# One core's four-layer image network: the last layer's experts as one unrolled stream over seven chunks

## The chip, the cores and the metric

The kernel runs on one core of a Trainium2 chip. The metric is device time in microseconds (us) of one execution; a kernel's time is the median of its runs. The core has a matrix engine (TensorE, PE in the rows, its weight loads as PEld), a vector engine (VectorE, DVE), a scalar engine for functions (ScalarE, ACT), GpSimd (POOL) and SyncE (SP), which issues most transfers. Each engine works through its own list of instructions; they wait for each other by semaphores. Matmuls write into PSUM, from which ACT and DVE read.

## The reference

The input is an image of shape (4, 56, 56, 64), and each of four layers adds a mixing part and a feed-forward part to it. The change lies in the last feed-forward part, a mixture of eight experts over the 12,544 tokens of 64 numbers, of which each token uses two:

```python
weights = top_p / top_p.sum(axis=-1, keepdims=True)
...
xn = (xt - mu) * jax.lax.rsqrt(var + LN_EPS)
xe = xn[None, :, :] * ln_g[:, None, :] + ln_b[:, None, :]
h = jax.nn.gelu(jnp.einsum('end,edh->enh', xe, W1) + b1[:, None, :], approximate=False)
y = jnp.einsum('enh,ehd->end', h, W2) + b2[:, None, :]
y_tok = jnp.transpose(y, (1, 0, 2))
sel = jnp.take_along_axis(y_tok, top_idx[:, :, None], axis=1)
out = (weights[:, :, None] * sel).sum(axis=1)
...
t = t + _L3_ffn_ref(_ln_t(t), L3_ffn_Wr, ...)
```

Its hidden width is 256. The sum t + ... is the output.

## The kernel before

The whole image stays in SBUF as `X`: 128 partitions, two halves of tokens interleaved. The layers run one after the other as stages; at the end of a stage all engines meet, ACT clears the semaphores of the stage before (L99), and the next stage starts. The function `gelu_expert_layer` normalizes the tokens into `xT` (channels on partitions, both halves of the tokens in one tile), finds the gates (`gates_T`, zero for the six experts that a token does not use), splits W1 into a high and a low 16-bit part, and then runs the experts. Every expert is computed for every token, and its hidden values are multiplied by the gate.

The tokens are worked in 7 chunks of 896 columns (two halves, so 1,792 tokens), each chunk in 2 sub-chunks of 448 columns, each of those in 16 steps: 8 experts times 2 blocks of 128 hidden units. So a chunk has 32 steps. For step k of a chunk the engines do:

- PE, *up* (L2888): four 16-bit matmuls into `psU[k % 2]`, for two halves of the tokens and two parts of W1.
- ACT, *gelu* (L2929): from `psU` into `act`.
- DVE, *product* (L2961): `act` times the gate into `hid[k % 2]`.
- PE, *down* (L2871): two 32-bit matmuls (four passes in the profile) that add to `psY`; PE issues it two steps later, after the up of step k + 2. The first down of a sub-chunk stands behind the bias matmuls (L2869).
- After every second up, PE spreads the next expert's gate row over all partitions (*broadcast*, L2859, into `psG`), and ACT copies it to `gate` (*spread*, L2914).

Around the 32 steps stands what belongs to a chunk. At its head ACT makes 16-bit high parts of the gates (L2919) and of the two halves of the tokens (L2923), DVE makes the low parts (L2949, L2953), all in the one tile `gs` and the two tiles `xs`; POOL copies the gates to `gt` (L2840). PE waits for all of that, and for the sum of the chunk before, ahead of its first broadcast (L2875 and the four lines behind it). At its end ACT has copied both halves of `psY` to `yc` (L2939), PE turns `yc` back to tokens on partitions with seven transposes into `psU[0]` (L2901), and DVE adds that to `X` (L2965). On PE, ACT, DVE and POOL the seven chunks are a hardware loop (`Fori`), one body in the program that is run seven times; its waits count with a register.

When the stage is over, `store_stage` has SP write the whole of `X` to `out` with two transfers (L3002) and wait for them, while ACT clears the semaphores of the expert stage (L99). Then `last_sets` clears 60 semaphores on SP (L144), and the program ends.

## Time and profile before

| what | value |
|---|---|
| three runs | 3938.62, 3942.55, 3942.08 us; median 3942.08 |
| the profiled execution, its time | 3936.23 us |
| its span in the trace | 3934.2 us |
| busy in the span: PE, DVE, ACT, POOL | 2851.4, 2337.9, 1322.8, 575.0 us |
| one execution of the chunk loop, from up of step 0 to the next chunk's | 74.10 us, of 3934.2 |

The profiled execution took 2 us more than its span, and 5.85 us less than the median of the runs. Busy shares are means over stages that have different limits; for this change only the stretch from about 3391 us to the end counts.

### The profile page before, as it was taken

How to read it: one execution, taken by the hardware profiler on the slowest of the kernel's cores; microseconds unless marked ns; L12 is line 12 of the kernel's file. 1: busy time of each engine (PE TensorE's matmuls, PEld its weight loads, DVE VectorE, ACT ScalarE, POOL GpSimd, SP SyncE). 2: the span in 40 equal slices, each digit the busy share in tenths (PEclk: the TensorE clock that was granted, in tenths of full speed). 3: DMA queues.
4: the chain of work that ended last, by engine and by line, in shares of the span. 5: the costliest groups of instructions: out<-in, count | busy, mean ns of one | idle time of the engine just before them, and what ended most of it. 6: DMA issues, size and time to landing. Idle time of an engine off the chain costs nothing. (4 is left out here: it accounts for less than half of the span.)

```text
span 3934.2 us, 52460 instructions
## 1 busy us (share of the span) xinstructions
PE 2851.4 (72%) x17099; PEld 1469.9 (37%) x17100; DVE 2337.9 (59%) x2782; ACT 1322.8 (34%) x1835; POOL 575.0 (15%) x767
## 2 busy tenths in 40 slices
PE   4399999999947654001999993788857486598997
PEld 3145445454536523000333331566632344222222
DVE  4799888888644645300666665677763705355554
ACT  2211111111024321000555552455633201477775
POOL 0000000000000003875455552100000100000000
PEclk8699999999979975555999996899978797799998
DMA  4600000000020019201000002000000000100001
GB/s 75 138 3 5 2 5 2 5 5 3 5 38 0 0 37 62 69 26 41 25 28 27 28 28 75 12 0 0 0 9 0 14 0 0 28 0 0 0 0 33
DMA packets 157655, 81.63 MB, mean 21 GB/s; under 512 B 126242, under 2 KB 147284, under 8 KB 156436
## 3 DMA queue, kind: packets, MB, share of 16 engines
q1 hardware_dynamic: 144148, 66.79, 9.1%
q0 software_dynamic: 13440, 13.99, 1.1%
q8 instruction: 36, 0.59, 0.1%
q14 instruction: 31, 0.25, 0.0%
HBM read 45.90 MB, written 34.84 MB: 21 GB/s over the span
## 5 line engine op out<-in xcount | busy, mean ns | idle before, releaser
L919 PE MATMUL na_psO<-xT,ident 128*128 128x448 f32 x1470 | 606.6, 569 | 59.4 <-DVE xT L726 59.3
L1934 DVE SCALAR_TENSOR_TENSOR gated_hid<-gated_psL,gated_undo,gated_sl 128x512 f32<-128x512 f32 x280 | 209.9, 749 | 411.6 <-ACT gated_sl L1892 405.9
L919 PEld LDWEIGHTS na_psO<-xT,ident 128*128 128x128 f32 x1470 | 291.3, 200 | 352.5 <-issue 264.7
L2961 DVE TENSOR_TENSOR gelu_hid<-gelu_gate,gelu_act 128x896 f32<-128x896 f32 x224 | 244.1, 1092 | 223.8 <-PE gelu_psY L2871 121.4
L722 DVE TENSOR_TENSOR xT<-na_sc,na_v 128x2800 f32<-128x2800 f32 x105 | 322.5, 3071 | 39.3 <-PE na_psO L919 35.1
L2929 ACT ACTIVATE gelu_act<-gelu_psU,gelu_b,gelu_undo 128x896 f32<-128x896 f32 x224 | 245.2, 1098 | 104.5 <-PE gelu_psU L2888 104.4
L1892 ACT ACTIVATE gated_sl<-gated_psU,gated_undo 128x512 f32<-128x512 f32 x280 | 192.4, 687 | 237.9 <-PE gated_psL L1816 237.9
L1766 POOL DMA_INDIRECT gated_y_rows<-gated_yr,gated_to x224 | 216.4, 966 | 214.6 <-DVE gated_yr L1924 161.6
L844 ACT ACTIVATE na_sc<-na_psS 128x392 f32<-128x392 f32 x105 | 52.1, 498 | 575.8 <-PE na_psS L907 575.8
L1816 PE MATMUL gated_psU<-gated_xs,gated_w 128*128 128x512 f16 x672 | 203.4, 385 | 34.1 <-DVE gated_hid L1934 33.4
L1564 POOL DMA_INDIRECT gated_sorted_x<-gated_in_rows,gated_in_seat x196 | 209.7, 1070 | 112.6 <-issue 112.6
L2871 PE MATMUL gelu_psY<-gelu_hid,gelu_w 128*64 128x448 f32 x896 | 216.3, 564 | 4.6 <-DVE gelu_hid L2961 4.6
L2888 PE MATMUL gelu_psU<-gelu_xs,gelu_w 128*128 128x448 f16 x896 | 218.2, 370 | 0.9 <-ACT gelu_act L2929 0.9
L1804 PE MATMUL gated_psX<-gated_ident,gated_xr 128*128 128x128 f16 x224 | 21.8, 220 | 243.4 <-DMA gated_xr<-gated_sorted_x 243.4
L1829 PE MATMUL gated_psY<-gated_hid,gated_wd 128*64 128x512 f32 x672 | 180.8, 617 | 0.0
L722 DVE TENSOR_TENSOR na_prod<-na_q,na_k 128x1400 f32 (+1 forms) x105 | 169.5, 1615 | 3.6 <-DVE na_pair L752 1.6
L1816 PE MATMUL gated_psL<-gated_xs,gated_w 128*128 128x512 f16 x560 | 167.6, 381 | 0.0
L907 PE MATMUL na_psS<-na_pair,ident 128*128 128x392 f32 x420 | 159.1, 502 | 0.0
L1048 POOL MEMSET na_out_w<- 128x128 f32 x1 | 0.2, 206 | 1029.3 <-POOLq L788 1029.3
L2888 PEld LDWEIGHTS gelu_psU<-gelu_xs,gelu_w 128*128 128x128 f16 x896 | 74.0, 101 | 198.8 <-issue 82.4
L1876 ACT ACTIVATE gated_xs<-gated_psX 128x512 f16<-128x512 f16 x56 | 33.0, 589 | 312.2 <-PE gated_psX L1804 312.2
L1816 PEld LDWEIGHTS gated_psU<-gated_xs,gated_w 128*128 x672 | 49.6, 97 | 199.0 <-issue 198.0
(523 smaller groups left out, 4818.1 us busy)
## 6 DMA issues: line engine op xcount, KB each, us to landing
gated_sorted_x<-gated_in_blank SPq DMA_DIRECT2D x1, 7392.0 KB, 23.6
gated_xr<-gated_sorted_x SPq DMA_DIRECT2D x56, 132.0 KB, 2.1
gated_out_y<-gated_y_rows SPq DMA_DIRECT2D x14, 448.0 KB, 6.1
gated_y_rows<-gated_yr,gated_to POOLq DMA_INDIRECT x224, 2.1
na_rows_o<-na_turned SPq DMA_DIRECT2D x60, 56.0 KB
na_rows_v<-na_qkv_rows SPq DMA_DIRECT2D x14, 224.0 KB, 3.1
xT<-na_rows_v SPq DMA_DIRECT2D x8, 392.0 KB, 16.8
gated_sorted_x<-gated_in_rows,gated_in_seat POOLq DMA_INDIRECT x196, 2.2
```

The costliest lines, as they stand in the source:

```text
L722: nc.vector.tensor_tensor(main, near(slice(E, E + MID), [P, K, n, MID]), slide(far[:, row, :, :]), ALU.mult).then_inc(sem, 1)
L919: last = nc.tensor.matmul(psO[parity][:, 0:HD * W], env.ident[:, :], ring[b][:, l].rearrange("p c j -> p (c j)"), start=(kr == 0 and l == ...
L1564: nc.gpsimd.indirect_dma_start(out=sorted_rows[:, :], out_offset=bass.IndirectOffsetOnAxis(ap=seat[k][:, t:t + 1], axis=0), in_=rows[k][:, ...
L1766: nc.gpsimd.indirect_dma_start(out=y_rows[:, :], out_offset=bass.IndirectOffsetOnAxis(ap=to[k][:, q:q + 1], axis=0), in_=yr[k][:, q, :], i ...
L1816: last = nc.tensor.matmul(ps[:, :], w13[p][:, bass.ds(e, 1), c0:c0 + P].rearrange("p a n -> p (a n)"), xs[k][:, :], start=(p == 0), stop=( ...
L1829: last = nc.tensor.matmul(psY[k][(j % 2) * C:(j % 2 + 1) * C, :], wd[k][:, j * C:(j + 1) * C], hid[k][j][:, :], start=(r == 0), stop=(r == 2))
L1892: nc.scalar.activation(sl[j % 2][:, :], psU[j % 2][:, :], ACT.Silu, scale=undo1[:, :]).then_inc(s["silu"], 1)
L1934: nc.vector.scalar_tensor_tensor(hid[k][j][:, :], psL[j % 2][:, :], undo3[:, :], sl[j % 2][:, :], ALU.mult, ALU.mult).then_inc(s["prod"], 1)
L2871: last = nc.tensor.matmul(psY[h * C:(h + 1) * C, 0:TC], w2[:, e, j, :], hid[k % 2][:, h, :], start=False, stop=(k % NS == NS - 1))
L2888: last = nc.tensor.matmul(psU[k % 2][:, bank(h)], w1[p][:, e, j * HT:(j + 1) * HT], xs[h][:, cols(t)], start=(p == 0), stop=(p == 1))
L2929: nc.scalar.activation(act_out[k % 2][:, :, :], both(psU[k % 2]), ACT.Gelu, bias=b1[:, e, j:j + 1], scale=undo[:, :]).then_inc(s["gelu"], 1)
L2961: nc.vector.tensor_tensor(hid[k % 2][:, :, :], gate[(t * NE + e) % 2][:, :, :], act_out[k % 2][:, :, :], ALU.mult).then_inc(s["prod"], 1)
```

## The change

The seven chunks become one list of 224 steps without a loop on PE, ACT and DVE. `gs` and `xs` get a second set, and ACT fills the set of chunk i + 1 behind gelu 24 of chunk i (`stage`), DVE's low parts following behind product 25 (`lows`). PE has no wait for a whole chunk any more; down of the last two steps of a chunk stands among the ups of the next one. `psY` gets a second buffer, used in turn by sub-chunks. The seven transposes go into `psY[1]` in two groups, of four and of three, behind steps 3 and 5 of the following chunk (`turn`), and the sum to `X` follows in two parts behind products 4 and 6 (`add`). The bias matmuls read `gates_T` itself, so that POOL's copy goes; POOL clears two tiles in place of one. SP stores each chunk, two transfers of 7 groups, when its sum is made, and waits for all 14 at the end of the stage; `store_stage` then stores nothing.

```diff
-        xs = [st.sb(f"xs{h}", [P, CCOL], F16) for h in range(2)]
-        gt = st.sb("gt", [2 * NE, CCOL])
-        gs = st.sb("gs", [P, CCOL], F16)
+        xs = [[st.sb(f"xs{k}{h}", [P, CCOL], F16) for h in range(2)] for k in range(2)]
+        gs = [st.sb(f"gs{k}", [P, CCOL], F16) for k in range(2)]
...
-        psY = st.ps("psY", [P, 512])
+        psY = [st.ps(f"psY{k}", [P, 512]) for k in range(2)]
...
+        ALL = NCH * SPC
+        PARTS = ((0, 4), (4, CG))
...
+                dst = env.out.rearrange("b h w c -> (b h w) c").rearrange("(a g p) c -> a p g c", a=2, p=P)
+                Xv = env.X[:, :, :].rearrange("p (g a) c -> p a g c", a=2)
+                for i in range(NCH):
+                    sp.wait_ge(s["added"], ONE + 2 * i + 2)
+                    for a in range(2):
+                        sp.dma_start(dst[a][:, i * CG:(i + 1) * CG], Xv[:, a, i * CG:(i + 1) * CG]).then_inc(s["stored"], 16)
+                sp.wait_ge(s["stored"], ONE + NCH * 2 * 16)
...
-                nc.gpsimd.memset(gs[:, :], 0.0).then_inc(s["cleared"], 1)
-                with pool.Fori(0, NCH) as i:
-                    pool.wait_ge(s["down"], ONE + i * SPC)
-                    nc.gpsimd.tensor_copy(gt[:, :], gates_T[:, bass.ts(i, CCOL)]).then_inc(s["staged"], 1)
+                for k in range(2):
+                    nc.gpsimd.memset(gs[k][:, :], 0.0).then_inc(s["cleared"], 1)
...
+                    sub = i * SUB + t
+                    ps = psY[sub % 2]
...
+                        if sub > 1:
+                            pe.wait_ge(s["copied"], ONE + sub - 1)
+                        if t == 1:
+                            pe.wait_ge(s["added"], ONE + 2 * i)
+                        g0 = i * CCOL + t * TC
...
+                def turn(i, half):
+                    pe.wait_ge(s["copied"], ONE + 2 * i + 2)
+                    if half == 1:
+                        pe.wait_ge(s["added"], ONE + 2 * i + 1)
+                    a, b = PARTS[half]
+                    for g in range(a, b):
+                        last = nc.tensor.transpose(psY[1][:, (g - a) * P:(g - a + 1) * P], yc[:, g * P:(g + 1) * P], env.ident[:, :])
+                    last.then_inc(s["turned"], 1)
+                broadcast(0)
+                for n in range(ALL):
+                    i, k = n // SPC, n % SPC
+                    t, e, j = steps[k]
+                    if k == 0:
+                        pe.wait_ge(s["split"], ONE + 2 * i + 2)
+                    pe.wait_ge(s["gelu"], ONE + max(n - 1, 0))
+                    for h in range(2):
+                        for p in range(2):
+                            last = nc.tensor.matmul(psU[k % 2][:, bank(h)], w1[p][:, e, j * HT:(j + 1) * HT], xs[i % 2][h][:, cols(t)],
+                                                    start=(p == 0), stop=(p == 1))
+                    last.then_inc(s["up"], 1)
+                    if j == NJ - 1 and n + 1 < ALL:
+                        broadcast((n + 1) // NJ)
+                    if n > 1:
+                        down(n - 2)
+                    if i > 0 and k in (3, 5):
+                        turn(i - 1, (k - 3) // 2)
+                down(ALL - 2)
+                down(ALL - 1)
+                turn(NCH - 1, 0)
+                turn(NCH - 1, 1)
...
+                def stage(i):
+                    if i > 1:
+                        act.wait_ge(s["bcast"], ONE + (i - 1) * BPC)
+                        act.wait_ge(s["up"], ONE + (i - 1) * SPC)
+                    c = slice(i * CCOL, (i + 1) * CCOL)
+                    nc.scalar.activation(gs[i % 2][0:2 * NE, :], gates_T[:, c], ACT.Copy, scale=X_SCALE).then_inc(s["gate_high"], 1)
...
+                        nc.scalar.activation(xs[i % 2][h][part(h), :], env.xT[part(h), c], ACT.Copy, scale=X_SCALE).then_inc(s["high"], 1)
...
+                def copy(sub):
+                    act.wait_ge(s["down"], ONE + (sub + 1) * NS)
+                    i, t = sub // SUB, sub % SUB
+                    if i > 0:
+                        act.wait_ge(s["turned"], ONE + 2 * i)
+                    nc.scalar.activation(yc[:, cols(t)], psY[sub % 2][:, 0:TC], ACT.Copy).then_inc(s["copied"], 1)
...
+                stage(0)
+                spread(0)
+                for n in range(ALL):
+                    i, k = n // SPC, n % SPC
+                    t, e, j = steps[k]
+                    act.wait_ge(s["up"], ONE + n + 1)
+                    act.wait_ge(s["prod"], ONE + max(n - 1, 0))
+                    nc.scalar.activation(act_out[k % 2][:, :, :], both(psU[k % 2]), ACT.Gelu,
+                                         bias=b1[:, e, j:j + 1], scale=undo[:, :]).then_inc(s["gelu"], 1)
+                    if j == NJ - 1 and n + 1 < ALL:
+                        spread((n + 1) // NJ)
+                    if k % NS == 1 and n > NS:
+                        copy(n // NS - 1)
+                    if k == 24 and i + 1 < NCH:
+                        stage(i + 1)
+                copy(NCH * SUB - 1)
...
+                def add(i, half):
+                    dve.wait_ge(s["turned"], ONE + 2 * i + half + 1)
+                    a, b = PARTS[half]
+                    x = env.X[:, 2 * (i * CG + a):2 * (i * CG + b), :]
+                    nc.vector.tensor_tensor(x, psY[1][:, 0:(b - a) * P].rearrange("p (g c) -> p g c", c=C), x, ALU.add).then_inc(s["added"], 1)
+                lows(0)
+                for n in range(ALL):
+                    i, k = n // SPC, n % SPC
+                    dve.wait_ge(s["spread"], ONE + n // NJ + 1)
+                    dve.wait_ge(s["down"], ONE + max(n - 1, 0))
+                    dve.wait_ge(s["gelu"], ONE + n + 1)
+                    nc.vector.tensor_tensor(hid[k % 2][:, :, :], gate[(n // NJ) % 2][:, :, :], act_out[k % 2][:, :, :],
+                                            ALU.mult).then_inc(s["prod"], 1)
+                    if i > 0 and k in (4, 6):
+                        add(i - 1, (k - 4) // 2)
+                    if k == 25 and i + 1 < NCH:
+                        lows(i + 1)
+                add(NCH - 1, 0)
+                add(NCH - 1, 1)
...
+            if env.stored:
+                return
```

Functions `spread`, `broadcast`, `down` and `lows` keep their work; their waits now count with constants over all 224 steps, and `broadcast` waits for DVE's low parts of the gates at the first expert of a chunk.

ACT, the head of a chunk before (registers and loop counters are the ISA and REGISTER_ALU rows; `gelu_gate` is the spread, `gelu_act` the gelu):

```order
L2919 ACT_TABLE_LOAD
L2919 ACTIVATE gelu_gs<-gelu_gates_T 16x896
L2921 ISA
L2923 REGISTER_ALU
L2923 ACTIVATE gelu_xs0<-xT 64x896
L2923 ISA
L2923 ACTIVATE gelu_xs1<-xT 64x896
L2911 REGISTER_ALU
L2914 ACTIVATE gelu_gate0<-gelu_psG 128x896
L2926 REGISTER_ALU
L2929 ACT_TABLE_LOAD
L2929 ACTIVATE gelu_act0<-gelu_psU0,gelu_b1,gelu_undo 128x896
```

ACT now, around step 24 of the first chunk, whose gelu is the second row:

```order
L2949 ACTIVATE gelu_gate0<-gelu_psG 128x896
L2968 ACTIVATE gelu_act0<-gelu_psU0,gelu_b1,gelu_undo 128x896
L2940 ACTIVATE gelu_gs1<-gelu_gates_T 16x896
L2942 ACTIVATE gelu_xs10<-xT 64x896
L2942 ACTIVATE gelu_xs11<-xT 64x896
L2968 ACTIVATE gelu_act1<-gelu_psU1,gelu_b1,gelu_undo 128x896
L2949 ACTIVATE gelu_gate1<-gelu_psG 128x896
L2968 ACTIVATE gelu_act0<-gelu_psU0,gelu_b1,gelu_undo 128x896
```

The three conversions moved from the head of the next chunk, where they stood behind a table load, to between gelus 24 and 25; in the loop both table loads stood in every chunk, now one stands in the whole stream, ahead of the first gelu.

DVE now, from the first chunk into the third (`gelu_hid` is the product, `X` the sum):

```order
L3011 TENSOR_TENSOR gelu_hid<-gelu_gate,gelu_act 128x896 x26
L2989 SCALAR_TENSOR_TENSOR gelu_gs<-gelu_gates_T,gelu_gs 16x896
L2993 SCALAR_TENSOR_TENSOR gelu_xs<-xT,gelu_xs 64x896 x2
L3011 TENSOR_TENSOR gelu_hid<-gelu_gate,gelu_act 128x896 x11
L3001 TENSOR_TENSOR X<-gelu_psY,X 128x512
L3011 TENSOR_TENSOR gelu_hid<-gelu_gate,gelu_act 128x896 x2
L3001 TENSOR_TENSOR X<-gelu_psY,X 128x384
L3011 TENSOR_TENSOR gelu_hid<-gelu_gate,gelu_act 128x896 x19
```

Where the three low parts stood ahead of product 0 of a chunk, they now stand between products 25 and 26 of the chunk before.

PE before, the end of the loop's body (`gelu_psU` from `gelu_xs` is the up, `gelu_psY` from `gelu_hid` the down):

```order
L2888 MATMUL gelu_psU<-gelu_xs,gelu_w 128x448 x4
L2871 MATMUL gelu_psY<-gelu_hid,gelu_w 64x448 x2
L2864 REGISTER_ALU
L2871 MATMUL gelu_psY<-gelu_hid,gelu_w 64x448 x2
L2864 REGISTER_ALU
L2871 MATMUL gelu_psY<-gelu_hid,gelu_w 64x448 x2
L2897 ISA
L2899 ISA
L2901 MATMUL gelu_psU<-ident,gelu_yc 128x128 x7
L2875 REGISTER_ALU
L2875 COMPARE_AND_BRANCH
```

PE now, steps 2 to 6 of a later chunk:

```order
L2914 MATMUL gelu_psU<-gelu_xs,gelu_w 128x448 x4
L2886 MATMUL gelu_psY<-gelu_gates_T,gelu_b 64x448 x2
L2888 MATMUL gelu_psY<-gelu_hid,gelu_w 64x448 x2
L2914 MATMUL gelu_psU<-gelu_xs,gelu_w 128x448 x4
L2868 MATMUL gelu_psG<-gelu_gs,gelu_sel 128x448 x2
L2888 MATMUL gelu_psY<-gelu_hid,gelu_w 64x448 x2
L2900 MATMUL gelu_psY<-ident,gelu_yc 128x128 x4
L2914 MATMUL gelu_psU<-gelu_xs,gelu_w 128x448 x4
L2888 MATMUL gelu_psY<-gelu_hid,gelu_w 64x448 x2
L2914 MATMUL gelu_psU<-gelu_xs,gelu_w 128x448 x4
L2868 MATMUL gelu_psG<-gelu_gs,gelu_sel 128x448 x2
```

The transposes of a chunk moved from behind its last down, with nothing of PE's between them and the next chunk, to among the ups and downs of the next chunk.

## Rows read from the trace of the kernel before

**Rows 1.** Chain that ended last, shares of the span by engine and line

```profile
PE gelu_psY L2871 5%; PE gelu_psU L2888 5%; PE gelu_psG L2859 1%; PE gelu_psY L2869 0%; ACT gelu_act L2929 0%; DVE gelu_xs L2953 0%; DVE gelu_hid L2961 0%; PE gelu_psY L2848 0%; ACT gelu_gs L2919 0%; ACT gelu_xs L2923 0%; ACT gelu_yc L2939 0%; DMA gelu_sel<-in_full_select 0%; SPq L2830 0%; ACT gelu_gate L2914 0%; ACT L2929 0%
```

**Rows 2.** Stretches of chunks 0 and 1: length; busy per engine (instructions); PEclk, DMA, GB/s

```profile
3398.88:3472.98 74.10, 66.84 (x304) 21.05 (x303) 39.21 (x36) 54.12 (x55) 0.93 (x1) 0.96 0.00 1
3472.98:3547.10 74.12, 67.34 (x305) 21.18 (x304) 39.21 (x36) 54.12 (x55) 0.93 (x1) 0.96 0.00 0
```

**Rows 3.** Timeline, two steps: start, length, engine, line, work, [idle before <-releaser]

```profile
3455.83 0.93 PE L2888 MATMUL gelu_psU<-gelu_xs,gelu_w 128*128 128x448 f16 x4
...
3456.69 0.97 PE L2871 MATMUL gelu_psY<-gelu_hid,gelu_w 128*64 128x448 f32 x4
3456.80 1.10 ACT L2929 ACTIVATE gelu_act<-gelu_psU,gelu_b,gelu_undo 128x896 f32<-128x896 f32 x1 [0.24 <-PE gelu_psU L2888]
...
3457.59 0.93 PE L2888 MATMUL gelu_psU<-gelu_xs,gelu_w 128*128 128x448 f16 x4
3457.93 1.09 DVE L2961 TENSOR_TENSOR gelu_hid<-gelu_gate,gelu_act 128x896 f32<-128x896 f32 x1 [0.73 <-ACT gelu_act L2929]
...
3458.56 1.10 ACT L2929 ACTIVATE gelu_act<-gelu_psU,gelu_b,gelu_undo 128x896 f32<-128x896 f32 x1 [0.67 <-PE gelu_psU L2888]
...
3459.74 0.93 PE L2888 MATMUL gelu_psU<-gelu_xs,gelu_w 128*128 128x448 f16 x4
```

**Rows 4.** Timeline, the boundary between chunks 0 and 1

```profile
3466.37 0.98 PE L2901 MATMUL gelu_psU<-ident,gelu_yc 128*128 128x128 f32 x7 [0.65 <-ACT gelu_yc L2939]
...
3467.62 0.95 ACT L2919 ACTIVATE gelu_gs<-gelu_gates_T 16x896 f16 x1
3468.48 1.90 ACT L2923 ACTIVATE gelu_xs<-xT 64x896 f16 x2
3468.72 1.08 DVE L2949 SCALAR_TENSOR_TENSOR gelu_gs<-gelu_gates_T,gelu_gs 16x896 f16<-16x896 f16 x1
3469.83 2.20 DVE L2953 SCALAR_TENSOR_TENSOR gelu_xs<-xT,gelu_xs 64x896 f16<-64x896 f16 x2
...
3472.26 0.92 PE L2859 MATMUL gelu_psG<-gelu_gs,gelu_sel 128*128 128x448 f16 x2 [4.92 <-DVE gelu_xs L2953]
...
3472.98 3.19 PE L2888 MATMUL gelu_psU<-gelu_xs,gelu_w 128*128 128x448 f16 x8
```

**Rows 5.** Timeline, the bias matmuls of sub-chunk 1 and the down behind them

```profile
3436.24 0.97 PE L2869 MATMUL gelu_psY<-gelu_gt,gelu_b 16*64 16x448 f32 x4 [0.29 <-ACT gelu_yc L2939]
...
3437.14 0.97 PE L2871 MATMUL gelu_psY<-gelu_hid,gelu_w 128*64 128x448 f32 x4
```

**Rows 6.** Timeline, the head of the first chunk

```profile
3392.21 1.28 ACT L2919 ACT_TABLE_LOAD   x1 [36.73 <-DVE gelu_b L2946]
```

**Rows 7.** Timeline, the end of the last chunk and the store

```profile
3906.62 0.93 PE L2888 MATMUL gelu_psU<-gelu_xs,gelu_w 128*128 128x448 f16 x4
...
3912.63 1.09 DVE L2965 TENSOR_TENSOR X<-gelu_psU,X 128x896 f32 x1 [2.82 <-PE gelu_psU L2901]
3914.00 7.07 SPq L3002 DMA_DIRECT2D out<-X  x2
```

**Rows 8.** Waits of SP's queue near the end: us in total, times, longest

```profile
SPq L120 <- DMA out<-X: 9.1, 1, 9.1
```

**Rows 9.** Transfers: count, KB each, median us from issue to landing

```profile
gated_out_y<-gated_y_rows SPq DMA_DIRECT2D x14, 448.0 KB, 6.1
...
na_rows_v<-na_qkv_rows SPq DMA_DIRECT2D x14, 224.0 KB, 3.1
```

**Rows 10.** Timeline of PE in the first layer, two equal groups of matmuls

```profile
79.66 4.05 PE L654 MATMUL na_qkv_ps<-na_qkv_w,xT 128*128 128x256 f32 x18
86.46 5.84 PE L654 MATMUL na_qkv_ps<-na_qkv_w,xT 128*128 128x256 f32 x18 [2.76 <-DVE na_qkv_rows L667]
```

**Rows 11.** Stretches, the second of those groups in part

```profile
88.00:90.00 2.00, 2.00 (x6) 1.56 (x5) 1.37 (x2) 0.00 (x0) 0.00 (x0) 0.50 1.37 210
```

**Rows 12.** DMA queues in 3391 to 3480 us: packets, MB, share of 16 engines

```profile
q8 instruction: 2, 0.03, 0.1%
```

More of the change, by code:

```diff
@@ L2786, in gelu_expert_layer @@
         split_stage(env, "gelu_split", w1_src, [NE, NJ * HT], w1[0], w1[1], undo, fold=d["gelu_ln_gT"])
-        s = st.sems("loaded cleared shift_ready shifted staged gate_high gate_split high split bcast spread up gelu prod down copied transposed added")
+        s = st.sems("loaded cleared shift_ready shifted gate_high gate_split high split bcast spread up gelu prod down copied turned added stored")
         w1f = st.sb("w1f", [C, NE, NJ * HT])
@@ L2851, in _, with broadcast @@
                 pe.wait_ge(s["shifted"], ONE + 1)
-                def broadcast(i, n):
+                def broadcast(m):
+                    i, n = m // BPC, m % BPC
                     t, e = n // NE, n % NE
-                    pe.wait_ge(s["spread"], ONE + i * SUB * NE + n)
+                    if n == 0:
+                        pe.wait_ge(s["gate_split"], ONE + i + 1)
+                    pe.wait_ge(s["spread"], ONE + m)
                     for h in range(2):
-                        last = nc.tensor.matmul(psG[:, bank(h)], sel[:, h, e, :], gs[:, cols(t)], start=True, stop=True)
+                        last = nc.tensor.matmul(psG[:, bank(h)], sel[:, h, e, :], gs[i % 2][:, cols(t)], start=True, stop=True)
@@ L2872, in down @@
                                                 start=False, stop=(k % NS == NS - 1))
                     last.then_inc(s["down"], 1)
-                with pe.Fori(0, NCH) as i:
-                    pe.wait_ge(s["staged"], ONE + i + 1)
-                    pe.wait_ge(s["gate_split"], ONE + i + 1)
-                    pe.wait_ge(s["split"], ONE + 2 * i + 2)
-                    pe.wait_ge(s["added"], ONE + i)
-                    broadcast(i, 0)
-                    for k, (t, e, j) in enumerate(steps):
-                        pe.wait_ge(s["gelu"], ONE + i * SPC + max(k - 1, 0))
-                        for h in range(2):
-                            for p in range(2):
-                                last = nc.tensor.matmul(psU[k % 2][:, bank(h)], w1[p][:, e, j * HT:(j + 1) * HT], xs[h][:, cols(t)],
-                                                        start=(p == 0), stop=(p == 1))
-                        last.then_inc(s["up"], 1)
-                        if j == NJ - 1 and t * NE + e + 1 < SUB * NE:
-                            broadcast(i, t * NE + e + 1)
-                        if k > 1:
-                            down(i, k - 2)
-                    down(i, SPC - 2)
-                    down(i, SPC - 1)
-                    pe.wait_ge(s["gelu"], ONE + (i + 1) * SPC)
-                    pe.wait_ge(s["copied"], ONE + (i + 1) * SUB)
-                    for g in range(CG):
-                        last = nc.tensor.transpose(psU[0][:, g * P:(g + 1) * P], yc[:, g * P:(g + 1) * P], env.ident[:, :])
-                    last.then_inc(s["transposed"], 1)
```

63 lines of the change are left out of this document (19 added, 44 removed).

## The prediction

> **What bounds the kernel now.** I read the chain of waits first: in the last layer's expert stage it lies almost wholly on PE, in down, up and broadcast, with ACT and DVE far behind [rows 1]. Then the stretches by chunk: every chunk takes 74.1 us, of which PE is busy some 67, DVE 39 and ACT 54 [rows 2]. So PE sets the pace; what matters is where it stands still.
>
> The timeline of two steps shows the pace inside a chunk: up at 3455.83, 3457.59 and 3459.74, so two steps take 3.91 us, and down follows up, and up follows down, with PE waiting for nobody (down to the next up 0.90 us, of which 0.75 is four passes) [rows 3]. ACT has 0.24 and 0.67 idle ahead of its gelus and DVE 0.73 ahead of a product, each for work of PE or ACT that had just ended. Those are the slacks that anything new on ACT and DVE may use.
>
> At the boundary between chunks PE is empty: behind the transposes come, one after another, a table load, ACT's high parts and DVE's low parts, and PE stands 4.92 us until 3472.26 [rows 4]. The eight matmuls of up after that take 3.19 us, where four take 0.93 in the middle of the chunk [rows 3, 4]: there PE runs at the lower of its two clock levels, after a stretch of little work. At the end SP needs 20.5 us from the last sum (3912.63 + 1.09) to the end of the span, most of it transfer [rows 7, 8].
>
> **The change part by part.**
>
> *The boundary, six times.* In a stream without a boundary a chunk costs 16 pairs of steps at 3.91, 62.56 us [rows 3]; two groups of bias matmuls at 0.90, from the start of one to the down behind it, 1.80 [rows 5]; and the transposes, 0.98 for seven [rows 4], in two groups now, each with a gap on PE of 0.15 as the other 32-bit groups have (0.90 - 0.75), so 1.3. The waits around them come out about even by the distances of [rows 3]: ACT's copy stands behind the spread of step 1, and PE comes to the first group some 3.6 us later; DVE's first part follows product 4 and ends about when PE comes to the second group. I count them at zero, 0.2 per chunk at most. That makes 65.66.
>
> *The burst, which is new.* The conversions of the next chunk cost what they did (2.76 us on ACT from 3467.62 to 3470.38, 3.31 on DVE from 3468.72 to 3472.03 [rows 4]) but now stand in the middle of the strict order of ACT and DVE. I set up 24 at time 0 and take the distances of [rows 3]. Gelu 24 ends at 2.07, the conversions at 4.83, so gelu 25 ends at 5.93 and not at 3.83. Product 25 ends at 7.05, DVE's low parts at 10.36, and only then comes product 26: it ends at 11.5, where it used to end at 7.10. PE wants it for down 26, which stands at 0.86 + 2 x 3.91 = 8.68. So PE waits some 2.8 us, nearly all of it in one piece; behind it ups 29 and 30, their gelus long done, are not late again. What is queued behind PE's wait is everything of PE's; ACT and DVE catch up meanwhile. The bounds: nothing, if the slacks of ACT and DVE took it all, and 4.4, the lateness of product 26 itself. I take 2.8, because each link is a row.
>
> A chunk then takes 68.46, 5.64 less than 74.10, and six boundaries give 33.8.
>
> *The clock.* A pause of 2.76 us in the first layer stands between two equal groups of 18 matmuls: the first takes 4.05, the second 5.84, and a stretch inside the second has a granted clock of 0.50, the level of 1.2 GHz [rows 10, 11]. So a pause as long as the burst's can cost 1.8 us more, six times 10.8. The burst's pause is hardly longer, and in the boundaries of before PE stood far longer, so I charge two in three, 1.2 each, 7.2 in all, with 0 and 10.8 as bounds.
>
> The Trainium skill speaks against this change at that place: its page TensorE: Matmul & The Clock Gate, section "HAM oscillation — how this bites in real kernels", says that a loop which leaves PE waiting in every turn gets the low clock again in every turn and pays the way back each time. By that rule all six bursts would pay, and the saving would be 3.6 us smaller; the rows of the first layer agree with it (1.8 us for one pause).
>
> *The first and the last chunk.* The head of the first chunk loses one table load of 1.28 from its path [rows 6], because a copy needs no table of its own in the stream, and its first broadcast no longer stands between DVE's last low part and up 0 (0.72, from 3472.26 to 3472.98 [rows 4]): 2.0 saved. The last chunk has no burst, but its two groups of transposes and sums stand one behind the other at the very end, some 0.5 more than the 7.10 from up 31 at 3906.62 to the end of the sum [rows 7]; against that it has no wait of the bias matmuls for a copy (0.29 at the second sub-chunk [rows 5], and PE's restart at step 2), about 1.2. Net 0.7 saved, between -0.5 and 1.2.
>
> *The store.* Before, the sum ends at 3913.72, the two issues run until 3921.07, the landing is waited for 9.1 more, so until 3930.2, and 4.0 follow until the end of the span [rows 7, 8]. Now only the last chunk's 448 KB are still to go; the transfers of 224 and 448 KB in this kernel land 3.1 and 6.1 us after their issue [rows 9], and I take 4.0. ACT's clears of the stage's semaphores, which lay under the store, now come behind it: no row shows them, but SP's 60 clears lie within the last 4.0 us, so ACT's 18 take between 0 and 4.0; I take 2.0. With 0.3 until the issue the tail is 0.3 + 4.0 + 2.0 + 4.0 = 10.3 in place of 20.5: 10.2 saved, between 6 and 13. The six earlier stores run beside a stage whose transfers are at nothing [rows 2].
>
> *At nothing:* POOL's copy and its second clear (POOL has 0.93 us of work per chunk [rows 2]), and the register instructions that go. A down to an up, with one between them, takes 0.90; bias matmuls to a down, with none, take 0.90 too [rows 3, 5], so PE did not wait for them. Stores wait on SP, which has nothing else to issue.
>
> Sum: 33.8 - 7.2 + 2.0 + 0.7 + 10.2 = 39.5 us. The profiled execution's 3936.2 becomes 3896.7. It lay 5.85 below the median of the runs shown; the saving taken from that median gives 3902.6, so 3903.
>
> **The rivals.**
>
> *The burst is hidden, or the clock stays.* With no clock loss 3895, with no burst at all 16.8 less, 3879. For it speaks that each slack is only a little too small, against it that product 26 is 4.4 late with some 1.6 of slack.
>
> *The list of instructions is fetched in the path.* The loop's body was fetched once: two packets of PE's in the stretch of the first chunk, and then the same instructions ran seven times. The stream needs that six times more, and two or three packets a chunk, some 15 in all. Two took 0.1% of 16 x 89 us, 1.4 (2.1 at the most that rounds to it), so 15 take up to 16 us: 3919, if each held PE. Against it: chunk 0, which had its fetches, took 74.10, and chunk 1, which had none, 74.12 [rows 2, 12].
>
> *The boundary stays.* If PE empties at each boundary as before, because one of the constants waits for a later event than I read, only the store is saved: 3932. Against it stands the order, where ups of the next chunk lie ahead of the last downs.
>
> *Slower: the low clock does not come back after a burst.* At the low level eight matmuls of up take 3.19 us [rows 4], so one takes 0.40 and a pair's 18 take 7.2 in place of 3.91, 3.3 more. The saving of 39.5 with 7.9 more (0.2%) is eaten from 7.9 us per burst on, which is 2.4 pairs, some 17 us at the low level after each of six bursts. With five pairs it is 99 less the 7.2 already counted, 3995. Against it: after the boundary, with far more standing still, the stretch of a chunk still has 0.96 of the full clock [rows 2].
>
> **How the numbers follow.** My forecast has 0.62 (its own range 3894 to 3911), the hidden burst or steady clock 0.20, the fetch 0.10, the boundary that stays 0.05, the low clock 0.03. Some 0.2%, 7.9 us, is what a measurement of this kernel can tell from no change. Faster by more: the first three and a little of the fourth, whose 3932 lies at the edge of 3934: 0.93. Within: 0.04. Slower: 0.03. Range 3884 to 3920: it takes in half of the hidden burst and the fetch at its bound.
>
> **What would show it.** Chunks about 68 to 70 us apart by up of step 0; in each of the first six chunks one pause of PE of 2 to 3 us ahead of a down, waiting for DVE's product, and none at the boundary; after some of these pauses matmuls at twice their length; from the last sum to the end some 10 us. It is wrong if pauses stand at chunk boundaries, if pairs of steps are not at 3.91, or if many short pauses of PE "for issue" appear.

## The result, and the profile after

The changed kernel takes 3889.41 us (median of 4 runs, 3883.13 to 3897.95), against 3942.01 for the kernel before beside it (4 runs, 3938.62 to 3942.55): a ratio of 0.9875, 95% interval 0.9862 to 0.9887, so 52.6 us less. The forecast was 3903 in a range of 3884 to 3920; the time lies inside that range, 13.6 us below the forecast.

The profiled execution is the slowest of the four, 3897.95 us with a span of 3896.2. That is no contradiction to the stage's gain: the layers ahead, whose code is the same in both kernels, reached the stage's first work on DVE 8.3 us later here than before (start, length, engine, line, work, [idle before <-releaser]; first before, then after):

```profile
3391.75 0.17 DVE L2946 TENSOR_TENSOR gelu_b<-gelu_psY,gelu_b 128x16 f32<-128x16 f32 x1 [16.59 <-PE gelu_psY L2848]
```

```profile
3400.03 0.17 DVE L2983 TENSOR_TENSOR gelu_b<-gelu_psY,gelu_b 128x16 f32<-128x16 f32 x1 [16.50 <-PE gelu_psY L2854]
```

From that moment to the end of the span it is 496.16 us here and 542.42 before, 46.3 less. In a second profiled execution of the same kernel (e1 below) it is 493.88, 48.5 less. The sizes of the change below are read from that moment on, unless a median is named.

Three stretches by chunk of the kernel after, from the up of one step 0 to the next (length; busy time of PE, PEld, DVE, ACT, POOL with instructions; PEclk, DMA share, GB/s):

```profile
3404.59:3472.90 68.31, 65.60 (x289) 20.11 (x289) 37.02 (x34) 50.91 (x53) 0.00 (x0) 0.95 0.00 1
3472.90:3542.61 69.71, 66.94 (x305) 20.79 (x303) 39.19 (x37) 51.09 (x54) 0.00 (x0) 0.98 0.03 7
3542.61:3610.82 68.21, 65.44 (x305) 20.51 (x304) 39.18 (x37) 51.10 (x54) 0.00 (x0) 1.00 0.03 7
```

They answer to [rows 2]. The 74.1 of before is now 68.2 to 69.7, the four behind the first two being 68.21, 68.21, 68.21 and 68.20. PE is busy for all but 2.8 of it; ACT has lost the table loads, and POOL's copy is gone. The 7 GB/s are the stores, which run beside the stream. The second and the third differ only in the clock: 69.71 at 0.98, 68.21 at 1.00.

Where PE still stands is in the middle of the chunk, at the conversions. The timeline there, chunk 1:

```profile
3525.37 1.90 ACT L2942 ACTIVATE gelu_xs<-xT 64x896 f16<-64x896 f32 x2
...
3527.30 1.10 ACT L2968 ACTIVATE gelu_act<-gelu_psU,gelu_b,gelu_undo 128x896 f32<-128x896 f32 x1
...
3528.53 1.09 DVE L3011 TENSOR_TENSOR gelu_hid<-gelu_gate,gelu_act 128x896 f32<-128x896 f32 x1 [2.67 <-ACT gelu_act L2968]
...
3529.65 1.08 DVE L2989 SCALAR_TENSOR_TENSOR gelu_gs<-gelu_gates_T,gelu_gs 16x896 f16<-16x896 f32 x1
...
3530.64 0.93 PE L2914 MATMUL gelu_psU<-gelu_xs,gelu_w 128*128 128x448 f16 x4
3530.76 2.20 DVE L2993 SCALAR_TENSOR_TENSOR gelu_xs<-xT,gelu_xs 64x896 f16<-64x896 f32 x2
...
3532.99 2.10 DVE L3011 TENSOR_TENSOR gelu_hid<-gelu_gate,gelu_act 128x896 f32<-128x896 f32 x2
...
3534.14 1.76 PE L2888 MATMUL gelu_psY<-gelu_hid,gelu_w 128*64 128x448 f32 x4 [2.57 <-DVE gelu_hid L3011]
...
3535.84 1.66 PE L2914 MATMUL gelu_psU<-gelu_xs,gelu_w 128*128 128x448 f16 x4
...
3538.70 0.93 PE L2914 MATMUL gelu_psU<-gelu_xs,gelu_w 128*128 128x448 f16 x4
...
3542.61 0.93 PE L2914 MATMUL gelu_psU<-gelu_xs,gelu_w 128*128 128x448 f16 x4
```

ACT makes the high parts, so gelu 25 is late and product 25 waits for it 2.67; behind that product stand DVE's low parts, and only behind them product 26; PE has issued all that it may and waits 2.57 for that product. The same pause of 2.57 stands in each of the first six chunks. In this one, the group of down behind it takes 1.76 instead of 0.97 and the next up 1.66 instead of 0.93: the lower of TensorE's two clock levels (the low clock below; from 3534.2 to 3536.8 the granted clock is 0.50). At 3538.70 an up takes 0.93 again. Of the boundary of [rows 4] nothing is left: at 3542.61 the up of the next step 0 takes 0.93, like those ahead of it, with no idle time in front, where the first eight took 3.19 before.

The end of the kernel after, which answers to [rows 7]:

```profile
3884.25 0.69 DVE L3001 TENSOR_TENSOR X<-gelu_psY,X 128x512 f32<-128x512 f32 x1 [2.37 <-PE gelu_psY L2900]
3885.09 0.52 PE L2900 MATMUL gelu_psY<-ident,gelu_yc 128*128 128x128 f32 x3 [0.87 <-DVE X L3001]
3885.65 0.56 DVE L3001 TENSOR_TENSOR X<-gelu_psY,X 128x384 f32<-128x384 f32 x1 [0.70 <-PE gelu_psY L2900]
3886.23 0.98 SPq L2840 DMA_DIRECT2D out<-X  x2
```

and the waits of SP's queue there, which answer to [rows 8] (engine, line <- what it waited for: us in total, times, longest):

```profile
SPq L2826 <- DMA out<-X: 2.5, 1, 2.5
SPq L120 <- PEq L120: 2.0, 1, 2.0
```

The issue of the two transfers takes 0.98 instead of 7.07, and SP waits 2.5 for the landing instead of 9.1. From the last sum's end (3886.21) to the end of the span it is 9.99 us instead of 20.44.

### The profile page after: what moved, and what is told of

Read it like the earlier page. It is cut to its first block and busy times, and to the rows that moved or that the text cites. A ratio compares the mean times of both kernels' runs of the same rounds, so it can differ in the third digit from the quotient of the medians.

```text
span 3896.2 us, 51275 instructions
## 1 busy us (share of the span) xinstructions
PE 2852.7 (73%) x17099; PEld 1472.5 (38%) x17100; DVE 2338.4 (60%) x2789; ACT 1303.4 (33%) x1822; POOL 566.7 (15%) x761
## 5 line engine op out<-in xcount | busy, mean ns | idle before, releaser
L919 PE MATMUL na_psO<-xT,ident 128*128 128x448 f32 x1470 | 614.3, 574 | 58.0 <-DVE xT L726 58.0
```

What stands on the lines that cost most here:

```text
L919: last = nc.tensor.matmul(psO[parity][:, 0:HD * W], env.ident[:, :], ring[b][:, l].rearrange("p c j -> p (c j)"), start=(kr == 0 and l == ...
```

## Experiments

The theory: six boundaries are worth 5.9 us each, the store about 10, the head 2.5; what remains to be had is the burst, the conversions that stand in one piece, and the clock falls after few of its pauses. The rivals: that the straight-line code or the fewer table loads bring the gain; that the unaltered layers became faster; that the low clock takes a part after every burst; that only one of the two conversion bursts matters. The kernels e1 to e4 stood on one chip, with 21 runs of before; e5 to e8 on another, with 7 of before; e9 by itself, with 9.

### e1: the same kernel again

Nothing is altered.

> The changed kernel, unaltered, for an interval. By the two traces the change saves 46.3 us from the first matmul of the expert stage to the end (549.55 us before, 503.27 after); the median of four runs fell by 52.6, and in the profiled execution the unchanged layers ahead of the stage took 8.3 us longer. Theory: the saving is that of the stage, 46 us, and the rest is the unchanged layers' own scatter, so the median lies at 3890 to 3898. Rival: the change also makes the layers ahead faster, so the median stays at 3889 or below and the stage starts earlier than before in the profile (below 3384 us).

Measured: 3886.77 us (4 runs, 3880.23 to 3889.09), ratio 0.9869 (0.9853 to 0.9885). Its first two stretches by chunk:

```profile
3389.14:3456.66 67.52, 64.80 (x289) 20.10 (x289) 37.02 (x34) 51.02 (x53) 0.00 (x0) 0.97 0.00 1
3456.66:3524.87 68.21, 65.43 (x306) 20.50 (x304) 39.20 (x37) 51.10 (x54) 0.00 (x0) 1.00 0.03 8
```

Every later chunk takes 68.21 too, with the same pause of 2.57 in each of the six, and after none of them does the clock fall. In the first profile it fell after two of six. From the end of such a pause to the next up of step 0 it took 8.5 us there (3464.35 to 3472.89, 3534.14 to 3542.61) and 6.96 everywhere else, so one fall cost 1.6 and the other 1.5. The second chunk was longer by that (69.71 against 68.21); the first was longer by 0.8 only (68.31 against 67.52), because at its head, which starts at the low clock in both executions, the granted clock was back after 3.0 us and not after 4.7, worth 0.8. So at this length of pause the clock is a matter of the single execution: 3.1 us for two falls, 2.3 in the sum of the chunks.

The median lies below the 3890 to 3898 that I had expected, so the layers ahead have to be looked at: this time they reached the stage at 3384.57, 15.5 us earlier than in the first profile of the same kernel. One group of instructions of the first layer shows the scatter, the same 1470 matmuls in the kernel after and then in e1, both in the first 1115 us:

```profile
L919 PE MATMUL na_psO<-xT,ident 128*128 128x448 f32 x1470 | 614.3, 574 | 58.0 <-DVE xT L726 58.0
```

```profile
L919 PE MATMUL na_psO<-xT,ident 128*128 128x448 f32 x1470 | 598.2, 562 | 60.7 <-DVE xT L726 60.6
```

That line takes 614.3 us in one and 598.2 in the other execution of one kernel, and 606.6 in the kernel before; the layers ahead scatter by some 8 us to either side. The rival that the change makes earlier layers faster finds no support: in e8 and e9 below, which have the same layers ahead, the median fell by 28.7 and 69.0 us and the stage of the profile by 28.6 and 67.9. A few us either way are not excluded.

### e2: the conversions pulled apart

```diff
 # ACT
-                    if k == 24 and i + 1 < NCH:
-                        stage(i + 1)
+                    for part_no, at in enumerate((20, 24, 28)):
+                        if k == at and i + 1 < NCH:
+                            convert(i + 1, part_no)
 # DVE
-                    if k == 25 and i + 1 < NCH:
-                        lows(i + 1)
+                    for part_no, at in enumerate((21, 25, 29)):
+                        if k == at and i + 1 < NCH:
+                            low(i + 1, part_no)
```

`convert` and `low` each do one of the three pieces: the gates, the first half of the tokens, the second.

> The changed kernel with the conversions of the next chunk pulled apart: ACT's three behind gelus 20, 24 and 28, DVE's three low parts behind products 21, 25 and 29. Theory (the burst is PE's pause): each conversion of 0.95 us on ACT and 1.1 us on DVE fits into the slack of a pair of steps, no pause of PE above 0.5 us is left inside a chunk, chunks are 65.6 us apart (68.2 less 2.57), 6 x 2.57 and two clock drops of 1.5 us less, so 18 us faster than the changed kernel: 3871 if that is at 3889. Rival (ACT and DVE are near their limits, total work is what counts): three smaller pauses that add up to the same 2.6 us, chunks stay at 68.2.

Measured: 3870.69 us (5 runs, 3865.15 to 3876.0), ratio 0.9826 (0.9811 to 0.9842), 16.1 us under e1. The first two chunks:

```profile
3396.88:3461.63 64.75, 64.75 (x288) 20.19 (x289) 37.12 (x34) 50.89 (x53) 0.00 (x0) 0.96 0.00 1
3461.63:3526.93 65.30, 65.24 (x305) 20.58 (x304) 39.29 (x37) 50.98 (x54) 0.00 (x0) 1.00 0.03 8
```

PE is busy for 65.24 of 65.30: no pause is left, and once it is up in the first chunk the clock stays up until the end of the last. The same conversions on the same engines, so the work, cost nothing; only their standing in one piece did, 68.21 - 65.31 = 2.9 us per chunk, 17.4 in six; from the stage's start to the end it is 17.3 less than in e1.

### e3: the kernel before, with its chunk loop written out

```diff
-                with act.Fori(0, NCH) as i:
+                for i in range(NCH):
```

The same on PE, DVE and POOL; the order within a chunk is unchanged. With the chunk's functions in straight line, one table load is left in the whole stage, where the loop had two in each turn.

> The kernel before with only the chunk loop written out seven times on every engine: same order, same single buffers, same boundary; both table loads of each chunk but one go, as in the changed kernel. Theory: of the 74.1 us per chunk only the table loads on the boundary's path go, 1.28 at its head and about 0.95 ahead of gelu 0, so chunks of 71.9 us and 15 us less in all, 3927; the other 31 us of the change need the staging ahead. Rival 1: the loop itself (branch, registers) is what costs at the boundary, then more than 25 us go. Rival 2: fetching the longer list costs time, then it is no faster than before, 3942 or more.

Measured: 3937.94 us (10 runs, 3932.89 to 3941.55), ratio 0.9996 (0.9987 to 1.0006): no change that the times can show, where I had expected 15 us. In the profile the stage is 3.0 us shorter (539.38 against 542.42), 1.6 at the head of the first chunk and 1.5 behind it. Two timelines show why it is not more. The boundary between chunks 0 and 1, first in the kernel before, some rows beside those of [rows 4]:

```profile
3465.77 0.54 ACT L2939 ACTIVATE gelu_yc<-gelu_psY 128x448 f32<-128x448 f32 x1 [2.20 <-PE gelu_psY L2871]
3466.33 1.28 ACT L2919 ACT_TABLE_LOAD   x1
...
3467.53 1.09 DVE L2965 TENSOR_TENSOR X<-gelu_psU,X 128x896 f32 x1 [2.83 <-PE gelu_psU L2901]
```

then in e3:

```profile
3471.46 0.93 ACT L2919 ACTIVATE gelu_gs<-gelu_gates_T 16x896 f16<-16x896 f32 x1
3471.71 0.95 PE L2901 MATMUL gelu_psU<-ident,gelu_yc 128*128 128x128 f32 x7 [0.73 <-ACT gelu_yc L2939]
...
3472.70 1.09 DVE L2965 TENSOR_TENSOR X<-gelu_psU,X 128x896 f32<-128x896 f32 x1 [2.75 <-PE gelu_psU L2901]
3473.82 1.08 DVE L2949 SCALAR_TENSOR_TENSOR gelu_gs<-gelu_gates_T,gelu_gs 16x896 f16<-16x896 f32 x1
...
3477.35 0.90 PE L2859 MATMUL gelu_psG<-gelu_gs,gelu_sel 128*128 128x448 f16 x2 [4.69 <-DVE gelu_xs L2953]
```

DVE's low parts stand behind two things: ACT's high part of the gates, and DVE's own sum to X of the chunk just ended, which waits for the transposes. Before, the one ended at 3467.62 + 0.95 = 3468.57 and the other at 3467.53 + 1.09 = 3468.62, as good as together. In e3 the table load is gone and ACT ends at 3472.39, but the sum still lasts until 3473.79, and the low parts start at 3473.82. The pause is 4.69 instead of 4.92. Taking one of two equally late chains away brings 0.2 us; the change took both away, since sum and conversions now lie inside chunks. The second load, ahead of gelu 0, is hidden too: gelu 0 starts 1.74 us behind up 0 instead of 2.48, but PE is then still working at the low clock, and up 2 starts 3.73 behind up 0, against 3.63 to 3.73 before. Only in two of the six chunks, where the clock was back sooner, does it start at 2.92 and 2.97, and those two take 73.4.

Nor does fetching the longer code show as a cost: the two queues of instructions moved 50 and 38 packets in e3 and in the kernel after, 36 and 31 in the kernel before, and e3's chunks are 73.4 to 74.5, against 74.1 (once 74.6) before.

### e4: the kernel before, with the store chunk by chunk alone

```diff
+                for i in range(NCH):
+                    sp.wait_ge(s["added"], ONE + i + 1)
+                    for a in range(2):
+                        sp.dma_start(dst[a][:, i * CG:(i + 1) * CG], ...).then_inc(s["stored"], 16)
+                sp.wait_ge(s["stored"], ONE + NCH * 2 * 16)
```

and the store at the end is left out, as in the change.

> The kernel before with only the store changed: each chunk stored when its sum is made, nothing at the end. Theory: the tail from the last sum to the end of the span goes from 20.5 us to 10.0 as in the changed kernel's trace, chunks stay at 74.1: 10.5 us less, 3931.5. Rival: the stores disturb the boundary's chain or the fetch of instructions; then chunks are longer than 74.1 and less than 8 us are saved.

Measured: 3928.47 us (10 runs, 3919.24 to 3937.33), ratio 0.9972 (0.9961 to 0.9983): 11.0 us less by the ratio, between 6.7 and 15.4. The chunks stay at 74.1 (once 74.3). The end in the timeline, then two waits of SP's queue:

```profile
3916.22 1.09 DVE L2972 TENSOR_TENSOR X<-gelu_psU,X 128x896 f32 x1 [2.82 <-PE gelu_psU L2908]
3917.34 0.98 SPq L2838 DMA_DIRECT2D out<-X  x2
```

```profile
SPq L2824 <- DMA out<-X: 2.5, 1, 2.5
SPq L120 <- PEq L120: 2.4, 1, 2.4
```

From the last sum's end to the end of the span it is 10.37 instead of 20.44. So the store is worth 10.1 by itself, and nearly the same, 10.45, together with the rest.

### e5 and e6: one burst alone

The kernel e2 with other step numbers; in e5 ACT's pieces stand apart and DVE's together, in e6 the other way round. Against e2:

```diff
 # e5: ACT, then DVE
-                    for part_no, at in enumerate((20, 24, 28)):
+                    for part_no, at in enumerate((20, 22, 24)):
-                    for part_no, at in enumerate((21, 25, 29)):
+                    for part_no, at in enumerate((25, 25, 25)):
 # e6: ACT, then DVE
+                    for part_no, at in enumerate((24, 24, 24)):
+                    for part_no, at in enumerate((25, 27, 29)):
```

> The changed kernel with ACT's conversions apart (behind gelus 20, 22 and 24) and DVE's three low parts still in one piece behind product 25. Theory (both bursts in series use up one slack of 1.6 us): product 25 is on time at 5.27 on the clock of up 24, the low parts end at 8.6, product 26 at 9.7, down 26 wanted at 8.68: a pause of 1.1 us per chunk, chunks 66.4 us apart. Rival (DVE's burst alone is the pause): 2.57 as in the changed kernel, 67.9 apart.

> The changed kernel with ACT's three conversions still in one piece behind gelu 24 and DVE's low parts apart (behind products 25, 27 and 29). Theory (series): gelu 25 ends at 5.93, product 25 at 7.05, one low part at 8.16, product 26 at 9.28: pauses of 0.3 for up 27 and 0.4 for down 26, some 0.7 us per chunk, chunks 66.0 apart. Rival (DVE's burst alone is the pause): no pause above 0.3, 65.4 apart.

Measured, one profiled run each: 3872.60 and 3880.73 us. The layers ahead scatter more than that, so the chunks decide. A chunk of e5 among the stretches, then the pause in a chunk of e5 in the timeline, then a chunk of e6:

```profile
3457.39:3523.93 66.54, 65.31 (x305) 20.57 (x304) 39.19 (x37) 50.98 (x54) 0.00 (x0) 1.00 0.03 8
```

```profile
3516.97 0.97 PE L2888 MATMUL gelu_psY<-gelu_hid,gelu_w 128*64 128x448 f32 x4 [1.17 <-DVE gelu_hid L3037]
```

```profile
3468.37:3534.34 65.97, 65.42 (x305) 20.49 (x303) 39.18 (x37) 51.04 (x54) 0.00 (x0) 1.00 0.03 8
```

DVE's burst alone costs 66.54 - 65.31 = 1.23 per chunk, ACT's alone 0.66, both in a row 2.90. That is more than the sum, 1.89, as expected if the two lie one behind the other on the way gelu 25, product 25, low parts, product 26, and the slack between PE and that way is used up once. The rival that only one of them matters falls. The clock falls after none of these pauses.

### e7: a longer burst

```diff
                         lows(i + 1)
...
+                        for h in range(2):
+                            nc.vector.scalar_tensor_tensor(waste[2 * i + h][...], env.xT[part(h), c], X_SCALE, xs[(i + 1) % 2][h][...], ...)
```

Two more conversions on DVE, into tiles that nobody reads.

> The changed kernel with two more DVE operations of 1.1 us behind the low parts of each burst, into tiles that nobody reads. Theory (the pause is product 26's lateness and adds up one to one; a longer pause brings the low clock more often): PE's pause is 2.57 + 2.2 = 4.8 us, chunks 70.4 apart without the clock, and the clock falls after most of the six pauses, not after none to two of them, 1.5 us each. Rival (the clock falls by chance, whatever the pause's length): two falls at most, chunks at 70.4.

Measured, one profiled run: 3908.23 us. The first two chunks among the stretches, then the pause of the first in the timeline:

```profile
3393.11:3464.25 71.14, 66.22 (x288) 20.35 (x288) 39.20 (x36) 50.91 (x53) 0.00 (x0) 0.94 0.00 1
3464.25:3536.06 71.81, 66.83 (x305) 20.76 (x304) 41.36 (x39) 51.07 (x54) 0.00 (x0) 0.98 0.03 7
```

```profile
3455.76 1.76 PE L2889 MATMUL gelu_psY<-gelu_hid,gelu_w 128*64 128x448 f32 x4 [4.77 <-DVE gelu_hid L3012]
```

PE's pause is 4.77, longer by 2.20 (the two conversions), and now every one of the six is followed by matmuls at the low level, a down of 1.76 here. The chunks are 71.14 to 73.3. Of the excess over e1's chunks (67.52 the first, 68.21 the others) 2.2 is the pause; the rest, 1.3 to 2.9, is the clock.

### e8: the stream with a single token tile

```diff
-                            last = nc.tensor.matmul(psU[k % 2][:, bank(h)], ..., xs[i % 2][h][:, cols(t)], ...)
+                            last = nc.tensor.matmul(psU[k % 2][:, bank(h)], ..., xs[0][h][:, cols(t)], ...)
...
```

The tokens' tile is single, so ACT and DVE may convert the next chunk's only after up 31 (at k == 31); the gates stay in double tiles, at 24 and 25.

> The changed kernel with one pair of xs tiles in place of two: gates are staged ahead behind gelu 24, but the tokens of the next chunk are converted only when the last up of this chunk is done, behind gelu 31 and product 31, as at the old boundary; the transposes, sums, stores and the downs of the last steps stay where the change put them. Theory (the old boundary's length came from the sum to X, copy and transposes in the chain, less from the conversions): on the clock of up 30, gelu 31 ends at 3.83, the conversions run to 5.7, the second low part to 7.5, up 0 comes 3.6 us late: chunks some 69 apart, about 5 more for the clock in all, so 3893. Rival (the double buffers are what saves): the boundary is nearly as long as before, chunks of 72 to 74 us, 3920.

Measured: 3907.83 us (4 runs, 3904.92 to 3912.04), ratio 0.9928 (0.9912 to 0.9945). A chunk among the stretches, then its head in the timeline:

```profile
3533.18:3604.86 71.68, 67.83 (x303) 21.02 (x303) 39.28 (x37) 51.26 (x53) 0.00 (x0) 0.95 0.03 7
```

```profile
3530.93 2.21 DVE L3027 SCALAR_TENSOR_TENSOR gelu_xs<-xT,gelu_xs 64x896 f16<-64x896 f32 x2 [0.33 <-ACT gelu_xs L2971]
...
3533.19 1.67 PE L2914 MATMUL gelu_psU<-gelu_xs,gelu_w 128*128 128x448 f16 x4 [3.79 <-DVE gelu_xs L3027]
...
3539.62 0.93 PE L2914 MATMUL gelu_psU<-gelu_xs,gelu_w 128*128 128x448 f16 x4
```

Transposes, sum and last downs lie inside the next chunk, as in the change, and the chunk falls from 74.1 to 71.7 (the second one to 70.8). I had expected 69 and 3893 in all. The pause came as expected (3.6 there, 3.79 here), but I had allowed the clock about 5 us for all six together, and it took 1.7 after the first pause and 2.5 to 2.6 after each of the others. PE stands 3.79 at the boundary for the one tile, and after each of six such pauses it runs at the low level for a while (up 1.67, six microseconds later 0.93). Beside the kernel after, e8 is 3.5 us longer per chunk and 21.1 slower in the median (3907.83 against 3886.77, from two groups of runs whose kernel before differs by 1.9). So of the 5.9 us per boundary, some 2.4 are what the stream does without double token tiles and 3.5 are the double token tiles, burst and clock counted in. What `psY`'s second buffer and the new source of the bias matmuls do within the 2.4, no run separates.

### e9: the best version found

e2 with the end of the kernel after shortened: the last seven transposes in one group and one sum, and no semaphore opened in the last, now empty stage, so that ACT has none of the expert stage's semaphores to clear behind the store (in the kernel after, 18):

```diff
-                turn(NCH - 1, 0)
-                turn(NCH - 1, 1)
+                for g in range(CG):
+                    last = nc.tensor.transpose(psU[0][:, g * P:(g + 1) * P], yc[:, g * P:(g + 1) * P], ...)
...
-        s = st.sems("stored")
+        if not env.stored:
+            s = st.sems("stored")
```

> The conversions apart as in the run before it, and two cuts at the end: the last chunk's seven transposes go into psU 0 in one group with one sum behind them, and ACT's clears of the stage's semaphores, which SP's 60 clears at the very end repeat, are left out. Theory: chunks stay at 65.3 us, from up 31 to the last sum 7.1 us in place of 7.6, from the last sum to the end 8.0 in place of 10.0: 2.5 us less than with the conversions apart alone, 3868, and 18.5 less than the changed kernel. Rival (what lies behind the last sum is the landing of the store and the meeting of the engines, ACT's clears are hidden): the tail stays at 10.0, 0.5 less.

Measured: 3867.39 us (5 runs, 3866.32 to 3873.99) against 3936.41, ratio 0.9829 (0.9815 to 0.9842). Two waits of SP's queue at its end:

```profile
SPq L2826 <- DMA out<-X: 2.5, 1, 2.5
SPq L120 <- PEq L120: 0.5, 1, 0.5
```

The wait for ACT's clears falls from 2.0 to 0.5, and the tail from 9.99 to 8.53. From the stage's start it is 474.51 us, 2.1 less than e2. The times alone do not tell the two apart (0.9826 and 0.9829 of the kernel before); against the changed kernel the stage is 19.4 to 21.7 us shorter in the profiles, and the ratios to the kernel before differ by 0.4%, some 16 us.

## Why the prediction came out as it did

The forecast took 39.5 us off a profiled execution. The two profiles of the changed kernel show 46.3 and 48.5 off the stage, and the medians fell by 52.6 and 51.6. So the time lies in the stated range, but 13.6 us under the forecast and under its own narrower range, 3894 to 3911. About half of that, 6.8, lies in the steps of the sum, the rest between the stage and the medians. Two of the steps missed in opposite directions, so that the sum came nearer than they did, which is luck:

| step | predicted saving, us | kernel after | e1 |
|---|---|---|---|
| head of the first chunk | 2.0 | 2.6 | 2.6 |
| six boundaries, without the clock | 33.8 | 36.5 | 36.5 |
| the last chunk | 0.7 | -1.0 | -1.0 |
| the clock | -7.2 | -2.3 | 0 |
| the store | 10.2 | 10.45 | 10.45 |
| sum | 39.5 | 46.3 | 48.5 |

The head is 7.13 - 4.57. The boundaries are the time from the first up 0 to the last chunk's: 445.1 before, 408.6 in e1, where the clock fell after no burst; the kernel after took 2.3 more, which stands in the row of the clock.

**The boundary, right in mechanism.** The chunk was put at 68.46 and is 68.21; without the burst it was put at 65.66 and is 65.31 in e2. The pause was put at 2.8 ahead of down 26, waiting for product 26, and it stands there, 2.57 in every chunk. The boundary is empty of waits, as foreseen. The term came out 2.7 larger: 1.5 from the 0.25 by which each chunk is shorter, 0.7 because the first chunk, which holds no transposes and downs of a chunk before it, takes 67.52, and 0.5 because one chunk before took 74.58 and not the 74.1 that I wrote of every chunk.

**The last chunk, wrong in sign.** I took 0.7 off it, and it is 1.0 longer, from its up 0 to the end of the last sum, first before, then after:

```profile
3843.97:3913.73 69.76, 66.90 (x302) 21.12 (x300) 35.96 (x33) 50.10 (x51) 0.00 (x0) 0.97 0.00 0
```

```profile
3815.44:3886.20 70.76, 67.83 (x318) 21.54 (x316) 38.36 (x37) 49.16 (x51) 0.00 (x0) 1.00 0.03 7
```

The tail from up 31 to the last sum was put at 7.6 and is 7.61, 0.5 more than before. But the way from up 0 to up 31 did not get 1.2 shorter; it grew from 62.65 to 63.16. The term counted the waits that go and left out the work that comes: the seven transposes and the last two downs of the chunk before now stand among this chunk's ups.

**The clock, the step that failed in size.** I reasoned from one pause of 2.76 us in the first layer, after which the clock fell [rows 10, 11], and charged 1.2 us for each of six bursts, two in three of the 1.8 seen there. The price of a fall was near, 1.5 and 1.6 (the row's 2.3 is their sum less the 0.8 at the first chunk's head); the rate was not. Of twelve pauses of 2.57, two were followed by the low clock. One observed fall was taken for a rate. The place of the Trainium skill that I weighed there (TensorE: Matmul & The Clock Gate, section "HAM oscillation — how this bites in real kernels") tells of a loop that waits some 3 to 5 us in every turn and starts each turn at the low clock. The trace agrees for waits of that length, 6 of 6 at 3.79 us in e8 and 6 of 6 at 4.77 in e7. To charge it to all six bursts, as I did in that paragraph, stretched it to shorter pauses, and of those of 2.57 only 2 in 12 paid. My rival "the clock stays", at 3895, was for this term nearer than the forecast.

**What happens at the boundary before, described too simply.** I wrote that behind the transposes come a table load, ACT's high parts and DVE's low parts, one after another. The load lies beside the transposes, and DVE's sum to X ends at the same moment as ACT's part of the gates. e3 showed that taking the load away shortens the pause by 0.2 us only. The term was not touched by that, as I took it as a difference of whole chunks and not as a sum of the links at the boundary; a forecast for e3's change from my description would have missed, and mine for e3 did.

**The head.** 1.28 for a table load and 0.72 for the broadcast were put together as 2.0, and 2.6 came. In e3, which has the load out of the way and the broadcast not, the head is 5.57, 1.56 less; the broadcast's share is then 1.0. Why each is 0.3 more than its row, I did not separate.

**The store.** Landing (2.5 from the end of the issue; I had taken 4.0 from the issue, and issue and landing together are 3.5), clears behind it (2.0, as taken); 4.5 lie elsewhere, where I had 4.3.

**The rivals.** Fetching showed no cost: some 15 more packets were named, 14 more came in that queue (36 to 50) and 7 in the other (31 to 38), which [rows 12] leave out, and neither e3 nor the chunks of 68.21 show a us of it. The low clock that does not come back did not appear: an up takes 0.93 again within some 5 us. The boundary that stays did not appear.

**The remainder.** The medians differ by 52.6 and 51.6 us, the stage by 46.3 and 48.5. The 3 to 6 us between lie within the intervals (e1's ratio allows 45.3 to 57.9) and within the scatter of the layers ahead. The same difference, the gain of the median less that of the stage, is 1.8 in e2, 0.1 in e8, 1.1 in e9, -0.2 in e4 and -2.6 in e3, so no run shows a cause of its own for it.

## What to carry to other kernels

Size a change of order from whole periods of a stage (pair of steps, chunk) and not from the links at the place where it stalls: a link that stands beside another equally long one is worth next to nothing by itself (0.2 us of pause in e3). Look in the same way at what moves into the first and the last period, and not only at what leaves them. Work moved into a strict in-order stream should go in pieces no longer than the slack of the engine that has to wait: the same conversions cost 2.9 us per chunk in one piece and nothing in three. And when a layer that nobody touched scatters by more than the gain in question, compare the stage from its own start.

## What the runs showed of the hardware

How long PE stood, and whether the matmuls behind ran at the low one of its two levels, in the chunks of this stage:

| PE's pause, us | in | followed by the low clock | cost seen, us per chunk |
|---|---|---|---|
| 1.17 | e5 | 0 of 6 | none |
| 2.57 | the kernel after, e1 | 2 of 12 | 1.6, 1.5 |
| 3.79 | e8 | 6 of 6 | 1.7 once, else 2.5 to 2.6, as 71.7 - (65.3 + 3.8) |
| 4.77 | e7 | 6 of 6 | 1.3 to 2.9 |

Up to the conversions PE had in all of them worked through steps at the pace of [rows 3]. I had not expected that pauses of one length, in the same code, would fall on both sides.

Nor had I expected that unaltered code in front would differ by up to 15 us between executions (the stage's start lies between 3384.6 and 3400.0 us in the profiles), nor that the written-out loop would move the time by no more than 0.13% either way.
